# Query features kept as two terms of a matmul, and the routing's position products and row numbers moved later in a fused attention and MoE kernel

**Profiler page.** How to read it: one execution, slowest core, us unless ns; L and a number is a source line. 1 busy time by engine, 2 the same in 40 slices (tenths; PEclk the granted TensorE clock), 3 DMA queues, 4 the chain that set the end, 5 groups by cost and what they waited for, 6 DMA issues and landing times.

```text
span 314.4 us, 6484 instructions
## 1 busy us (share of the span) xinstructions
PE 266.9 (85%) x1950; PEld 207.0 (66%) x1950; DVE 227.5 (72%) x840; ACT 173.7 (55%) x521; POOL 156.0 (50%) x166
## 2 busy tenths in 40 slices
PE   2589979797979789657699999999997968999994
PEld 1266756575657567444477888888896866777683
DVE  4889999899999998954218656675768696565543
ACT  2468868687869787522044534433302767666551
POOL 4221228685878686677700666555756424421000
PEclk9989999799999999955899999999999799999999
DMA  6979998744333511111345244323131534121112
GB/s 170 271 201 190 223 260 191 208 146 147 117 127 119 195 38 44 46 34 45 98 100 154 78 153 143 110 91 123 53 97 53 167 96 156 51 69 33 33 35 67
DMA packets 43271, 37.19 MB, mean 118 GB/s; under 512 B 4386, under 2 KB 38710, under 8 KB 43238
## 3 DMA queue, kind: packets, MB, share of 16 engines
q1 hardware_dynamic: 35398, 28.11, 33.4%
q0 software_dynamic: 3328, 6.54, 6.2%
q10 hardware_dynamic: 4512, 2.13, 2.4%
HBM read 20.85 MB, written 16.33 MB: 118 GB/s over the span
## 4 chain that ended last, share of the span: by engine, by line
PE 47%; DVE 26%; issue 11%; POOL 8%; ACT 3%; DMA 3%; DVEq 0%; POOLq 0%; ACTq 0%; SPq 0%
PE ps L1377 12%; PE ps L1389 11%; PE ps L1468 9%; PE ps L1460 7%; POOL slots L487 4%; DVE stat L725 2%; DVE qab L961 2%; DVE kab L925 2%; DVE topi L825 2%; ACT xh L678 1%; POOL pairs L551 1%; PE ps L1450 1%; DVE logit L814 1%; DVE h L886 1%; DMA slots<-xa,row_u 1%
## 5 line engine op out<-in xcount | busy, mean ns | idle before, releaser
L487 POOL DMA_INDIRECT slots<-xa,row_u x64 | 64.5, 1008 | 33.4 <-DVE row_u L858 18.0
L551 POOL DMA_INDIRECT pairs<-ys,slot_tok x40 | 42.3, 1058 | 41.1 <-issue 24.6
L669 ACT ACTIVATE hid<-ps,bcol 128x384 f32<-128x384 f32 x64 | 30.4, 523 | 53.2 <-PE ps L1377 52.6
L1389 PEld LDWEIGHTS ps<-w,hid 128*128 128x128 f32 x320 | 39.2, 192 | 3.2 <-issue 2.1
L1377 PE MATMUL ps<-xeT,w 128*128 128x256 f32 (+1 forms) x128 | 40.3, 449 | 0.9 <-DVE xeT L1028 0.9
L1389 PE MATMUL ps<-w,hid 128*128 128x128 f32 x320 | 39.6, 275 | 1.3 <-ACT hid L669 0.7
L1468 PEld LDWEIGHTS ps<-f,hid 128*128 128x128 f32 x256 | 32.0, 192 | 10.2 <-issue 4.8
L1468 PE MATMUL ps<-f,hid 128*128 128x128 f32 x256 | 33.4, 277 | 0.9 <-ACT hid L704 0.9
L1460 PE MATMUL ps<-hT,f 128*128 128x256 f32 (+1 forms) x88 | 33.4, 495 | 0.7 <-ACT hT L688 0.7
L1377 PEld LDWEIGHTS ps<-xeT,w 128*128 128x128 f32 x128 | 23.4, 198 | 11.0 <-issue 2.2
L704 ACT ACTIVATE hid<-ps,vec 128x256 f32<-128x256 f32 (+1 forms) x44 | 23.6, 561 | 10.3 <-PE ps L1460 10.3
(11 more groups left out here) (168 smaller groups left out, 587.1 us busy)
## 6 DMA issues: line engine op xcount, KB each, us to landing
w<-in_w SPq DMA_DIRECT2D x16, 256.0 KB, 4.1
pairs<-res SPq DMA_DIRECT2D x8, 512.0 KB, 4.2
slots<-empty SPq DMA_DIRECT2D x9, 330.0 KB, 8.3
xs<-slots SPq DMA_DIRECT2D x8, 330.0 KB, 3.8
ac<-pairs SPq DMA_DIRECT2D x5, 512.0 KB, 3.9
rows<-mod_rows SPq DMA_DIRECT2D x14, 128.0 KB, 3.7
x<-in_x SPq DMA_DIRECT2D x3, 512.0 KB, 5.7
ac<-pairs SPq DMA_DIRECT2D x6, 256.0 KB, 2.7
```

Source lines behind the costliest of these rows:

```text
L487: pool.indirect_dma_start(slot_d[:, :], bass.IndirectOffsetOnAxis(row_u[:, t, k:k + 1], 0), xa[:, t, :], None, bounds_check=SLOTS - 1, oob ...
L551: pool.indirect_dma_start(pair_d[:, :], bass.IndirectOffsetOnAxis(slot_tok[q][:, t:t + 1], 0), ys[q][:, t, :], None, bounds_check=TOPK * T ...
L669: act.activation(hid[:, q, k, a:b], ps[:, 2 + 2 * (k % 2) + i, 0:b - a], ACT.Gelu, bias=bcol[:, q, k:k + 1]).then_inc(gelu_ok, 1)
L1389: ins = pe.matmul(ps[:, 6 + i, at:at + P], hid[:, q, k, P * t:P * t + P], w2[:, q, k, :], start=(k == 0), stop=(k == HB - 1))
```

**Starting point.**

| | before |
|---|---|
| median of 3 runs | 314.67 us (313.83 to 314.74) |
| profiled execution | 316.41 us, its span 314.4 us |
| VectorE busy | 227.5 us, 72% |
| TensorE busy | 266.9 us, 85% |
| ScalarE busy | 173.7 us, 55% |
| GpSimd busy | 156.0 us, 50% |

**Task.**

```python
def phi(x):
    return jax.nn.elu(x) + 1.0            # = min(exp(x), 1) + relu(x)

x = L0_attn_x                             # 16 x 256 x 128, f32
h = _layernorm(x) * (1 + ca) + sa         # per-batch modulation
# attention on rmsnorm(h): 16 heads of 8, chunks of 64 tokens
q = phi(apply_rope(heads(x @ Wq + bq)))
k = phi(apply_rope(heads(x @ Wk + bk)))
def step(carry, inp):                     # over the chunks
    S, Z = carry
    qc, kc, vc, gc = inp
    S = S + jnp.einsum('bhtd,bhte->bhde', kc, vc)
    Z = Z + kc.sum(axis=2)
    num = jnp.einsum('bhtd,bhde->bhte', qc, S)
    den = jnp.einsum('bhtd,bhd->bht', qc, Z)[..., None] + 1e-06
    return ((S, Z), gc * (num / den))
# then a top-2 router over 8 experts with capacity 640 (gelu MLP 128-512-128),
# and x + gb * ffn(_layernorm(x) * (1 + cb) + sb), ffn 128-512-128
```

**Modification.** The query features are no longer summed on VectorE. ScalarE writes relu(-qa), then relu(qa) and exp(-relu(-qa)), the last two side by side in qphi, and TensorE multiplies both with the state and adds them up in PSUM (16 matmuls in the source instead of 8). qneg shares the buffer junk. The position products go from ahead of the projections to behind them, and into bank 5 for the groups that used bank 6. VectorE's route_place and route_slots go from behind the shift of h to behind the rotary sum of the keys.

```diff
--- before.py
+++ after.py
@@ -174,10 +174,9 @@
         qa = sb("qa", [P, SEQ])
         kexp = sb("kexp", [P, TPB, C])
         krel = sb("krel", [P, TPB, C])
-        qexp = sb("qexp", [P, SEQ])
-        qrel = sb("qrel", [P, SEQ])
+        qneg = junk[:, :, :].rearrange("p t c -> p (t c)")
         kphi = sb("kphi", [P, 2, TPB, C])
-        qphi = sb("qphi", [P, 2, SEQ])
+        qphi = sb("qphi", [P, 2, 2, SEQ])
         vone = sb("vone", [P, 2 * TPB, 2, SIDES, SW])
         gate = sb("gate", [P, 2, SIDES, TPB, SD])
         state = sb("state", [P, CHUNKS, SW])
@@ -249,8 +248,8 @@
         ld_rows = sems("ld_rows")
         (xhat_ok, h_ok, h_step, ms1_ok, r1_ok, hn_ok, hn_tr, hnT_ok) = (
             sem(n) for n in ("xhat_ok", "h_ok", "h_step", "ms1_ok", "r1_ok", "hn_ok", "hn_tr", "hnT_ok"))
-        (kk_mm, vg_mm, q_mm, kab_ok, qab_ok, ka_ok, qa_ok, krel_ok, qexp_ok, qrel_ok, kphi_ok, qphi_ok, v_ok, g_ok) = (
-            sem(n) for n in ("kk_mm", "vg_mm", "q_mm", "kab_ok", "qab_ok", "ka_ok", "qa_ok", "krel_ok", "qexp_ok", "qrel_ok",
+        (kk_mm, vg_mm, q_mm, kab_ok, qab_ok, ka_ok, qa_ok, krel_ok, qneg_ok, kphi_ok, qphi_ok, v_ok, g_ok) = (
+            sem(n) for n in ("kk_mm", "vg_mm", "q_mm", "kab_ok", "qab_ok", "ka_ok", "qa_ok", "krel_ok", "qneg_ok",
                              "kphi_ok", "qphi_ok", "v_ok", "g_ok"))
         (kvA_mm, kvB_mm, stateA_ok, stateB_ok, num_mm, gnum_ok, den_ok, rden_ok, o_ok, o_tr, oT_ok) = (
             sem(n) for n in ("kvA_mm", "kvB_mm", "stateA_ok", "stateB_ok", "num_mm", "gnum_ok", "den_ok", "rden_ok", "o_ok", "o_tr", "oT_ok"))
@@ -301,7 +300,8 @@
         def pos_ps(g):
 
             n = TPB * GROUPS[g][1] + 1
-            return ps[:, route_bank(g), 128:128 + EXPERTS * n].rearrange("p (t e) -> p t e", e=EXPERTS)
+            bank = 5 if route_bank(g) == 6 else route_bank(g)
+            return ps[:, bank, 200:200 + EXPERTS * n].rearrange("p (t e) -> p t e", e=EXPERTS)
 
         def tiles_of(g):
 
@@ -595,14 +595,17 @@
                 if live(key, 2):
 
                     act.wait_ge(qa_ok, s - 1)
-                    wait(act, qphi_ok, s - 2)
-                    act.activation(qrel[:, :], qa[:, :], ACT.Relu).then_inc(qrel_ok, 1)
+                    wait(act, num_mm, s - 3)
+                    act.wait_ge(ms1_ok, min(s, BATCH))
+                    act.activation(qneg, qa[:, :], ACT.Relu, scale=-1.0).then_inc(qneg_ok, 1)
+                    act.activation(qphi[:, q, 1, :], qa[:, :], ACT.Relu)
                 if s - 4 in ENDS:
                     g = ENDS[s - 4]
                     act.wait_ge(ldiff_ok, g + 1)
                     act.activation(xa[:, tiles_of(g), TH], ldiff[:, 0:TPB * GROUPS[g][1]], ACT.Tanh, scale=0.5).then_inc(tanh_ok, 1)
                 if live(key, 2):
-                    act.activation(qexp[:, :], qa[:, :], ACT.Exp).then_inc(qexp_ok, 1)
+                    act.wait_ge(qneg_ok, s - 1)
+                    act.activation(qphi[:, q, 0, :], qneg, ACT.Exp, scale=-1.0).then_inc(qphi_ok, 1)
                 if live(key, 3):
 
                     act.wait_ge(x1_ok, s - 2)
@@ -617,6 +620,7 @@
                     act.wait_ge(h_ok, s + 1)
                     wait(act, r1_ok, s - 1)
                     wait(act, ms1_ok, s)
+                    wait(act, qphi_ok, s - 1)
                     for t in range(TPB):
                         ins = act.activation(junk[:, t, :], h[:, j, t, :], ACT.Square, scale=float(C) ** -0.5,
                                              accum_out=ms1[:, q, t:t + 1])
@@ -895,7 +899,7 @@
                     dve.wait_ge(h_step, s + 1)
                     dve.tensor_tensor(h[:, j, :, :], h[:, j, :, :], rows[:, q, 0:C].unsqueeze(1).to_broadcast([P, TPB, C]),
                                       ALU.add).then_inc(h_ok, 1)
-                if s - 4 in ENDS:
+                if s - 4 in ENDS and not live(key, 1):
                     route_place(ENDS[s - 4])
                     route_slots(ENDS[s - 4])
                     if ENDS[s - 4] >= LATEG:
@@ -913,11 +917,6 @@
                     norm_moments(2)
                 if key == 3:
                     norm_bias(2)
-                if live(key, 2):
-                    dve.wait_ge(qexp_ok, s - 1)
-                    wait(dve, num_mm, s - 3)
-                    dve.scalar_tensor_tensor(out=qphi[:, q, :], in0=qexp[:, :], scalar=1.0, in1=qrel[:, :],
-                                             op0=ALU.min, op1=ALU.add).then_inc(qphi_ok, 1)
                 if live(key, 1):
 
                     dve.wait_ge(kk_mm, s)
@@ -927,6 +926,9 @@
                     wait(dve, krel_ok, s - 1)
                     dve.tensor_tensor(by_halves(ka[:, :, :]), by_halves(kab[:, 0, :, :]),
                                       by_halves(kab[:, 1, :, :])[:, :, ::-1, :], ALU.add).then_inc(ka_ok, 1)
+                if s - 4 in ENDS and live(key, 1):
+                    route_place(ENDS[s - 4])
+                    route_slots(ENDS[s - 4])
                 if live(key, 2):
 
                     dve.wait_ge(num_mm, s - 1)
@@ -962,7 +964,7 @@
                                                        in1=qtab[:, cols], op0=ALU.add, op1=ALU.mult)
                     ins.then_inc(qab_ok, 1)
                     dve.wait_ge(qab_ok, s)
-                    wait(dve, qrel_ok, s - 1)
+                    wait(dve, qphi_ok, s - 1)
                     dve.tensor_tensor(qa[:, :], qab[:, 0:SEQ], qab[:, SEQ:2 * SEQ], ALU.add).then_inc(qa_ok, 1)
                 if live(key, 1):
 
@@ -1244,23 +1246,9 @@
                     pe.wait_ge(kphi_ok, s)
                     pe.wait_ge(v_ok, s)
                     wait(pe, stateB_ok, s - 1)
+                    if s - 4 in ENDS:
+                        pe.wait_ge(slot_ok, ENDS[s - 4] + 1)
                     kv_second(1 - q).then_inc(kvB_mm, 1)
-                if s - 3 in ENDS:
-                    g = ENDS[s - 3]
-                    n = TPB * GROUPS[g][1]
-                    hot = hots[GROUPS[g][1] - 1]
-                    if g == 0:
-                        pe.wait_ge(tri_ok, 1)
-                    pe.wait_ge(hot_ok, g + 1)
-                    pe.wait_ge(logit_ok, g + 1)
-                    wait(pe, gnum_ok, min(s - 1, BATCH))
-                    pe.matmul(pos_ps(g), tri[:, :], hot[:, 0:n + 1, 0, :], start=True, stop=False)
-                    pe.matmul(pos_ps(g)[:, 0:n, :], tri[:, :], hot[:, 0:n, 1, :], start=False, stop=False)
-                    for t in range(n):
-                        for k in range(TOPK):
-                            ins = pe.matmul(pos_ps(g)[:, t + 1:n + 1, :], ones[:, :], hot[:, t:t + 1, k, :].to_broadcast([P, n - t, EXPERTS]),
-                                            start=False, stop=(t == n - 1 and k == TOPK - 1))
-                    ins.then_inc(pos_mm, 1)
                 if live(key, 0):
 
                     if key == 0:
@@ -1277,23 +1265,40 @@
                     spread_bias(vg_ps, slice(C, 3 * C))
                     project(kk_ps, q, slice(0, C)).then_inc(kk_mm, 1)
                     project(vg_ps, q, slice(C, 3 * C)).then_inc(vg_mm, 1)
+                if s - 3 in ENDS:
+                    g = ENDS[s - 3]
+                    n = TPB * GROUPS[g][1]
+                    hot = hots[GROUPS[g][1] - 1]
+                    if g == 0:
+                        pe.wait_ge(tri_ok, 1)
+                    pe.wait_ge(hot_ok, g + 1)
+                    pe.wait_ge(logit_ok, g + 1)
+                    pe.wait_ge(stateB_ok, min(s, BATCH))
+                    pe.matmul(pos_ps(g), tri[:, :], hot[:, 0:n + 1, 0, :], start=True, stop=False)
+                    pe.matmul(pos_ps(g)[:, 0:n, :], tri[:, :], hot[:, 0:n, 1, :], start=False, stop=False)
+                    for t in range(n):
+                        for k in range(TOPK):
+                            ins = pe.matmul(pos_ps(g)[:, t + 1:n + 1, :], ones[:, :], hot[:, t:t + 1, k, :].to_broadcast([P, n - t, EXPERTS]),
+                                            start=False, stop=(t == n - 1 and k == TOPK - 1))
+                    ins.then_inc(pos_mm, 1)
                 if live(key, 1):
 
                     pe.wait_ge(qphi_ok, s)
                     wait(pe, gnum_ok, s - 1)
-                    if s - 3 in ENDS:
-                        pe.wait_ge(slot_ok, ENDS[s - 3] + 1)
                     pe.wait_ge(stateA_ok, s)
                     pe.wait_ge(stateB_ok, s)
                     wait(pe, x1_ok, s - 1)
                     if key == 1:
                         pe.wait_ge(modT_ok, 1)
-                    for c in range(CHUNKS):
-                        at = CHUNK * (c % 2)
-                        for g in range(SIDES):
-                            side = slice(SD * g, SD * g + SD)
-                            ins = pe.matmul(num_ps[at:at + CHUNK, TPB * g + c // 2, :], qphi[side, 1 - q, CHUNK * c:CHUNK * c + CHUNK],
-                                            state[side, c, :], start=True, stop=True)
+                    for t in range(TPB):
```

(8 more changed lines are left out.)

**After the run.** Slower: a run takes 2.4% more time than it did.

The kernel after takes 322.5 us (median of 4 runs, 321.32 to 323.88), the kernel before 314.52 us (313.83 to 314.74). The ratio is 1.0242 with a 95% interval of 1.0213 to 1.0272: the change costs 8 us. The forecast was 315.6 us, at most 318.0.

What follows compares the result with a forecast made beforehand. It took the chain row_u, scatter, r, hn, product, den in the six routing steps to outweigh VectorE's saving: 314.7 + 2.4 lost there - 1.5 saved in steps without routing = 315.6 us, range 311.5 to 318.0.

Steps and rivals of the forecast that it cites:

- The direction and the place of the loss: Attention phase, six steps with routing inside the loop: most of VectorE's gain lost on another chain, kernel a little slower, 315.6 us.
- The step of the chain from row_u to hn: Routing steps: row_u 1.0 us later delays scatter and r; hn begins 0.2 us later instead of 0.4 us earlier.
- The step from hn to the loss per pair: hn through projections and product to the next step's den: about 0.4 us lost in each of six pairs, 2.4 us.
- the doubled product: TensorE's state product, both terms: takes 0.48 us more, can't move ahead of the projections, den up to 0.7 us later.
- The step on the steps without routing: Steps at the start and end of the attention phase: save about 0.3 us in each of five, 1.5 us.
- The position products behind the projections: TensorE, attention phase: moving them frees TensorE earlier in half the steps, but there the wait isn't the last; no gain counted.

Runs made afterwards that it cites:

- the first experiments: Four follow-up runs: two terms alone, moves alone, whole change with r ahead of the scatter, whole change with place and slots back; kernel before beside them: median 314.55 us.

**Why the prediction was wrong.**

**The direction and the place of the loss were right, the size was not.** The kernel was forecast 1 us slower, at 315.6 us, and became 8 us slower, 322.5 us, well outside the range.

**The main cause is the move of the place and the slots on VectorE, and of the position products with it.** With these moves alone the kernel took 324.08 us against 314.55, with the two-term features alone 316.6 us. GpSimd's stream waits for the row numbers (row_u) with a scatter, and r, the power of the next norm, stands behind it. row_u ends 1.0 us later, so hn, the normed h, waits 0.7 us for r, and hn feeds TensorE's transposes, the projections, the product with the state and so den, the denominators that VectorE reads. A swap in GpSimd's stream shows it: with r ahead of that scatter, and all the rest of the change left in, the kernel took 317.7 us, 4.8 us less (by the interval, between 2.3 and 6.5 us). With VectorE's place and slots alone put back it took 318.7 us.

**The step of the chain from row_u to hn: right in kind, less than half in size.** The forecast said that hn begins 0.2 us later in its step, where without the wait it would come 0.4 us earlier. row_u's delay of 1.0 us was right, but the scatter took 1.22 us in place of 0.97, and hn began 5.44 us after VectorE's scaling of h at the start of its step instead of 4.94: 0.5 us later. The duration of an operation taken over from the old schedule was the mis-sized term.

**The step from hn to the loss per pair, the one that failed most: 0.4 us forecast, 0.5 to 2.25 us measured.** The forecast gave 0.4 us for a routing step and the step behind it, six times. Measured were five such pairs: 0.56 and 0.79 us at full clock in both kernels, 0.53 us with a clock fall in both, 1.25 and 2.25 us with a fall after the change alone, 5.4 us together in place of 2.4. The forecast followed hn only to den. It left out that ScalarE, in order, makes xhat, the normalized input, of the next step behind hn; in one step the scaling of h waited 0.83 us for it. The state update and the rotary product waited too. In the last pair, at full clock, the routing step took 6.97 us instead of 6.47, so the 0.5 us of hn went into it whole, and the step behind it, with the doubled product, 8.17 instead of 7.88. With r ahead of the scatter the same two took 6.15 and 8.13 us: at full clock the wait costs 0.86 us in this pair (and 0.53 us in the first one, 17.12 against 16.59 us). The doubled product was forecast at 0.48 us; it brought den 0.36 us later (0.91 us behind the product's start instead of 0.55).

**Not foreseen: the clock.** In one routing step TensorE was busy for 1.89 us of the 3 us before the transposes of hn, at 98.3 us, where it had been busy for 2.51 of the 3 us up to the same operation in the kernel before. At 98.6 us its granted clock fell to 0.50, the 1.2 GHz level, until 102.1 us. The eight projections took 2.34 us instead of 1.47, and the pair of steps 16.60 us instead of the 15.14 of the pair after it. So the fall cost 1.5 us there. The middle of the phase has three falls after the change and one before; the four executions of the changed kernel had mean clocks of 0.947 to 0.958, those of the kernel before beside the first experiments 0.961 to 0.967. The Trainium skill, "TensorE: Matmul & The Clock Gate", Part 1, says that the clock is gated by a monitor of how busy TensorE has lately been; the traces bear this out in part. Between 45 and 130 us the two kernels in which hn waits for r have three falls each, the other six none or one. But one routing step later in the same trace TensorE was busy for the same 1.89 us of 3, and the clock stayed at 1.00:

```profile
95.30:98.30 3.00, 1.89 (x16) 1.48 (x16) 2.72 (x8) 1.32 (x5) 2.61 (x3) 1.00 0.48 176
111.88:114.88 3.00, 1.89 (x16) 1.48 (x16) 2.73 (x8) 1.34 (x5) 2.59 (x3) 1.00 0.86 343
```

(The columns are the stretch, its length, the busy time of TensorE, its weight loads, VectorE, ScalarE and GpSimd, the granted clock, the DMA share and GB/s.)

**The step on the steps without routing: wrong.** It had them save 0.3 us each, 1.5 us in all. In fact VectorE's scaling of h in the first routing step with slots to place came at 42.86 us instead of 42.46, 0.4 us later, and from the last routing step inside the loop to the last row numbers another 1.0 us was lost. With the two-term features alone that scaling came at 43.20, and with only one of the two terms multiplied at 42.24. So the product ate the saving there. The same shows late in the loop. From the den of a routing step over o, the transpose, oT, hn, the projections and the product to the next den it was 6.21 us in the kernel before, 6.21 us with the qphi operation gone and one term multiplied, and 6.58 us with both multiplied: VectorE's summing of the query features (qphi) has no part in that stretch, the doubled product has. VectorE was 94% busy before, but that stretch was as long as its work: the product ended at 98.37 and den began at 98.44, right behind it. In the stretch from there to the den of the next routing step 0.21 of the 0.42 us came through (7.92 us instead of 8.13). Multiplying one term in place of two brought the time of the two-term kernel from 1.0051 to 0.998 of the kernel before, which is 2.2 us, and left 0.6 us of VectorE's 6.7 (by the interval, none to 1.4). GpSimd took some of the rest: in two steps VectorE's router logits wait for its power of the second norm, 1.1 us in all in the kernel before and 2.2 us with the two-term features, one term multiplied or both.

**The position products behind the projections: said to be neutral, they cost 2.1 us** (318.7 us with them there and VectorE's part put back, 316.6 us with both put back). VectorE then waits for them 0.24 us in each of the six routing steps inside the loop, 1.5 us, and for 0.4 to 0.6 us in three steps behind it.

**What stays open.** How the 4.8 us that came back divide between the wait and the clock isn't settled: the two are tied, as the wait makes the idle time. In the two pairs that can be compared at full clock the wait costs 0.53 and 0.86 us; the two pairs with a fall after the change alone hold 3.5 of the 6.8 us between the traces. Why the clock falls in one pair and not in another of the same shape isn't shown. Nor is it tested what ScalarE's third activation costs: every kernel with the two-term features has it.

**What to carry to other kernels.**

Here a scatter that waited for a late producer held up what stood behind it in its engine's stream. So before a producer is moved later, look at what its consumer's engine does next: a 0.74 us power that needs nothing of the scatter stood behind the scatter's wait, and by that came onto the main loop. And an engine that is 94% busy need not set the pace: compare the loop through all engines with its work, by asking which of two waits ends last and by how much. Here the margin was 0.1 us in every second step, and taking 0.42 us off a step brought nothing there and 0.2 us in the other.

**What the runs showed of the hardware.**

Accumulating in two terms has a price of its own: 32 instead of 16 matmuls of 64x64x72 showed 0.73 instead of 0.48 us in the profile, and where VectorE was waiting for them, the time from the first one's start to the reader's start rose from 0.55 to 0.91 us. The latter is the better price, as it is what the reader waits for. The first scatter of a group took 1.21 to 1.27 us behind a late row_u instead of the 0.97 of most groups in the kernel before; with the two-term features and row_u not late it took 1.12 to 1.16 us, so the lateness is not all of it. The Trainium skill, "Perfetto Trace Analysis", GPSIMD Engine Instruction, advises to time GpSimd's work by the spacing of starts and not by reported durations; the trace agrees here, as r began 1.22 us after that scatter's start instead of 0.99 us, so the 0.23 us are real. TensorE's granted clock fell to 0.50 in the middle of a phase in which it was over 80% busy, for 3.3 to 3.5 us at a time in the changed kernel, and twice for 7 us with the moves alone.
